# Layer 1's attention: the past state summed over normalised tokens and multiplied by the values' weights afterwards

### What is the reference?

```python
h = _layernorm(x, axis=-1) * (1 + ca) + sa
h_in = _rmsnorm(h, norm1_w)
q = (h_in @ wq).reshape(B, S, H, dqk).transpose(0, 2, 1, 3)
k = (h_in @ wk).reshape(B, S, H, dqk).transpose(0, 2, 1, 3)
v = (h_in @ wv).reshape(B, S, H, dv).transpose(0, 2, 1, 3)
o_pre = h_in @ w_og
i_pre = _soft_cap(h_in @ w_ig + b_ig).transpose(0, 2, 1)
f_pre = _soft_cap(h_in @ w_fg + b_fg).transpose(0, 2, 1)
...
logfg = jax.nn.log_sigmoid(f_pre)
Fcum = jnp.cumsum(logfg, axis=-1)
Dmat = Fcum[..., :, None] - Fcum[..., None, :] + i_pre[..., None, :]
causal = jnp.tril(jnp.ones((S, S), dtype=bool))
Dmat = jnp.where(causal, Dmat, -jnp.inf)
m = jnp.max(Dmat, axis=-1, keepdims=True)
Smat = jnp.exp(Dmat - m)
qk = jnp.einsum('bhsd,bhtd->bhst', q, k) / jnp.sqrt(jnp.float32(dqk))
C = qk * Smat
n = jnp.maximum(jnp.abs(jnp.sum(C, axis=-1, keepdims=True)), jnp.exp(-m))
h = jnp.einsum('bhst,bhtd->bhsd', C / n, v)
```

### Which lines change?

Values of the 8 chunks are no longer computed. Weighted keys (now with the inverse root once more in them) are multiplied by the normalised tokens `hx` with two columns beside them, the root and a one. The sum is transposed, scaled by the modulation and the norm's weight, and multiplied by the values' weights; the shift's part is the sum of the weighted keys times `shift_v`, a row worked out early. The two columns give the denominator and that sum of keys. The own chunk's layernorm factors and inverse root are picked by the mask out of those of all chunks, where they were computed anew. Some copies change between ACT and DVE, among them the late half's second block of `hT` (to DVE), the late keys and `qT` (to ACT), and the order of PE's list changes with them. `own_values`, `early_keys_out`, `queries_by_heads` and `own_out` stand in the diff.

```diff
-            def values(pair):
-                for c in (2 * pair, 2 * pair + 1):
-                    last = project(hT[:, :, c * P:(c + 1) * P], wkvif[:, :, KZ:], V_BANKS[pair], (c % 2) * D)
-                last.then_inc(s["v_mm"], 1)
-
             pe.wait_ge(s["ld_mod"], 48)
             mod_gates(1, [wgate1[:, k, :] for k in range(KC)], 7).then_inc(s["mod_mm"], 1)
             ln_transpose(2, 4, 0)
-            keep_warm(4, 6)
-
             pe.wait_ge(s["ld_attn"], 7 * 16)
+            pe.wait_ge(s["mod_w"], 1)
+            pe.wait_ge(s["x_ready"], TC // 2 + 1)
+            for k in range(KC):
+                last = mm(ps[0:1, 0, 0:D], modw[:, 0, k:k + 1], wkvif[:, k, KZ:], start=k == 0, stop=k == KC - 1)
+            last.then_inc(s["v_mm"], 1)
             pe.wait_ge(s["ln_h"], 9)
...
-            pe.wait_ge(s["ln_h"], 11)
+            pe.wait_ge(s["ln_h"], 10)
+            pe.wait_ge(s["own_h"], 1)
...
             pe.wait_ge(s["own_norm"], 1)
-            for b in (7, 0):
-                for k in range(KC):
-                    last = nc.tensor.transpose(ps[:, b, k * P:(k + 1) * P], xno[:, k * P:(k + 1) * P], ident[:])
+            for k in range(KC):
+                last = nc.tensor.transpose(ps[:, 0, k * P:(k + 1) * P], xno[:, k * P:(k + 1) * P], ident[:])
             last.then_inc(s["own_T"], 1)
-            values(0)
-            pe.wait_ge(s["sq_own"], KC)
-            pe.wait_ge(s["rms_sd"], 2)
-            square_sum(TC).then_inc(s["ss_mm"], 1)
-            pe.wait_ge(s["own_h"], 2 * KC)
-            pe.wait_ge(s["k_sb"], 1)
+            pe.wait_ge(s["own_h"], 1 + KC)
             project(hwo, wqo, OWN_QO_BANK).then_inc(s["v_mm"], 1)
             project(hwo, wkvif, OWN_KV_BANK).then_inc(s["v_mm"], 1)
-            values(1)
-            pe.wait_ge(s["q_sb"], 1)
-            pe.wait_ge(s["v_sb"], 1)
-            nc.tensor.transpose(ps[:, 6, 2 * P:3 * P], kk[:, TC, :], ident[:])
-            pe.wait_ge(s["k_sb"], 2)
-            nc.tensor.transpose(ps[:, 5, 3 * P:4 * P], qq[:], ident[:]).then_inc(s["own_T"], 1)
-            values(2)
+            pe.wait_ge(s["k_sb"], 1)
+            keep_warm(5, 3)
             pe.wait_ge(s["fold_ready"], 1)
             fall = ps[:, 0, 0:NK * H]
...
+            pe.wait_ge(s["q_sb"], 1)
+            nc.tensor.transpose(ps[:, 1, 0:P], kk[:, TC, :], ident[:])
+            nc.tensor.transpose(ps[:, 1, P:2 * P], qq[:], ident[:]).then_inc(s["own_T"], 1)
...
-            values(3)
-            pe.wait_ge(s["kT_ready"], 1)
+            keep_warm(3, 3)
             pe.wait_ge(s["a_ready"], 1)
-            nc.tensor.transpose(ps[0:H, 5, 0:P], amax[:], ident[:])
-            nc.tensor.transpose(ps[0:H, 5, P:2 * P], at[:, TC, :], ident[:]).then_inc(s["own_T"], 1)
-
+            nc.tensor.transpose(ps[0:H, 2, 0:P], amax[:], ident[:])
+            nc.tensor.transpose(ps[0:H, 2, P:2 * P], at[:, TC, :], ident[:]).then_inc(s["own_T"], 1)
+            pe.wait_ge(s["q_sb"], 2)
             pe.wait_ge(s["qbd_ready"], 1)
             scores(0)
-            pe.wait_ge(s["q_sb"], 3)
-            scores(1)
...
+            pe.wait_ge(s["kT_ready"], 2)
+            pe.wait_ge(s["ld_own"], 3 * 16)
+            causal_mask(0)
...
+            pe.wait_ge(s["qbd_ready"], 2)
+            scores(1)
             pe.wait_ge(s["v_ones"], 1)
-            pe.wait_ge(s["q_sb"], 5)
-            for c in range(TC):
-                if c % HC == 0:
-                    pe.wait_ge(s["ks_late" if c else "ks_ready"], 1)
-                last = mm(ps[:, 1, 0:H * VE], ks[:, c].rearrange("p h n -> p (h n)"), vext[:, c].rearrange("p h v -> p (h v)"),
-                          start=c == 0, stop=c == TC - 1)
+            for n, c in enumerate([*range(HC, TC), *range(HC)]):
+                if n % HC == 0:
+                    pe.wait_ge(s["ks_ready" if n else "ks_late"], 1)
+                last = mm(ps[:, 1, 0:D + 2], ks[:, c].rearrange("p h n -> p (h n)"), hx[:, c, :],
+                          start=n == 0, stop=n == TC - 1)
             last.then_inc(s["states_mm"], 1)
 
-            for h in range(H):
-                if h % 4 == 0:
-                    pe.wait_ge(s["pr_ready"], h // 4 + 1)
-                last = mm(ps[:, 0, P + h * VE:P + (h + 1) * VE], pr[:, h, :], vext[:, TC, h, :], start=True, stop=True)
-            last.then_inc(s["intra_mm"], 1)
...
+            def own_values(half):
+                pe.wait_ge(s["pr_ready"], half + 1)
+                for h in range(4 * half, 4 * half + 4):
+                    last = mm(ps[:, 0, P + h * VE:P + (h + 1) * VE], pr[:, h, :], vext[:, h, :], start=True, stop=True)
+                return last
+
+            own_values(0)
+            pe.wait_ge(s["m_sb"], 1)
+            nc.tensor.transpose(ps[0:1, 2, D:D + P], sums[:, D + 1:D + 2], ident[:])
+            for k in range(KC):
+                last = nc.tensor.transpose(ps[:, 2 + 4 * k, 0:P], sums[:, k * P:(k + 1) * P], ident[:])
+            last.then_inc(s["states_mm"], 1)
+            own_values(1).then_inc(s["intra_mm"], 1)
+            pe.wait_ge(s["m_sb"], 2)
             pe.wait_ge(s["sbd_ready"], 1)
+            mm(ps[:, 7, 0:D], key_sum[0:1, :], shift_v[0:1, :], start=True, stop=False)
+            for k in range(KC):
+                last = mm(ps[:, 7, 0:D], sumsT[:, k, :], wkvif[:, k, KZ:], start=False, stop=k == KC - 1)
+            last.then_inc(s["states_mm"], 1)
+            pe.wait_ge(s["sbd_ready"], 2)
             mm(ps[:, 3, P:P + H * VE], qT[:], sbd[:].rearrange("p h v -> p (h v)"), start=True, stop=True)\
...
+            root_mean_square(0, slice(0, HC))
             key_input(1, late, 0)
-            key_input(1, late, 1)
-            root_mean_square(0, slice(0, HC))
+            act.wait_ge(s["own_h"], 1)
             squares(1, late)
-            act.wait_ge(s["tile_var"], 1)
-            A(sd[:, 0:1], mv[:, 0, 1:2], ACT.Sqrt, bias=eps[:, 1:2]).then_inc(s["tile_sd"], 1)
             root_mean_square(1, slice(HC, TC))
-            act.wait_ge(s["own_T"], 1)
-            for k in range(KC):
-                A(sq[:, k, T:], ps[:, 7, k * P:(k + 1) * P], ACT.Square, bias=modc[:, 1, 0, k:k + 1],
-                  scale=modc[:, 1, 1, k:k + 1]).then_inc(s["sq_own"], 1)
-            root_mean_square(2, slice(TC, NK))
...
-            act.wait_ge(s["v_mm"], 2)
-            act.wait_ge(s["rinv_ready"], 4)
+            act.wait_ge(s["rinv_ready"], 3)
+            act.wait_ge(s["v_mm"], 3)
             A(qq[:], ps[:, OWN_QO_BANK, 0:QK], ACT.Copy, scale=rown[:, 0:1])
-            A(sg[:], ps[:, OWN_QO_BANK, QK:QK + D], ACT.Copy, scale=rown[:, 1:2])
-            act.wait_ge(s["v_sb"], 2)
-            A(kk[:, TC, :], ps[:, OWN_KV_BANK, 0:QK], ACT.Copy, scale=rinv[:, 1, TC:NK]).then_inc(s["q_sb"], 1)
+            A(kk[:, TC, :], ps[:, OWN_KV_BANK, 0:QK], ACT.Copy, scale=rinv[:, TC:NK]).then_inc(s["q_sb"], 1)
+            A(vext[:, :, 0:DV], ps[:, OWN_KV_BANK, KZ:NKV].rearrange("p (h v) -> p h v", h=H), ACT.Copy, scale=rinv[:, TC:NK])
+            act.wait_ge(s["own_T"], 2)
+            A(qT[:], ps[:, 1, P:2 * P], ACT.Copy)
+            A(kT[:], ps[:, 1, 0:P], ACT.Copy).then_inc(s["kT_ready"], 1)
             nc.scalar.preload_act_table_set("exp_and_others")
-            act.wait_ge(s["own_T"], 2)
-            A(kT[:], ps[:, 6, 2 * P:3 * P], ACT.Copy).then_inc(s["kT_ready"], 1)
-            act.wait_ge(s["q_sb"], 1)
-            values_out(1)
-            values_out(2)
-            A(sg[:], sg[:], ACT.Tanh).then_inc(s["q_sb"], 1)
-            values_out(3)
+            A(sg[:], ps[:, OWN_QO_BANK, QK:QK + D], ACT.Tanh, scale=rown[:, 1:2]).then_inc(s["q_sb"], 1)
+            for c in range(HC, TC):
+                last = A(kk[:, c, :], ps[:, 2 + c // 2, c % 2 * KZ:c % 2 * KZ + QK], ACT.Copy, scale=rsq[:, c:c + 1])
+            last.then_inc(s["kT_ready"], 1)
...
+            act.wait_ge(s["states_mm"], 1)
+            A(sums[:], ps[:, 1, 0:D + 2], ACT.Copy).then_inc(s["m_sb"], 1)
+            act.wait_ge(s["states_mm"], 2)
+            A(key_sum[0:1, :], ps[0:1, 2, D:D + P], ACT.Copy)
+            A(sumsT[:, 0, :], ps[:, 2, 0:P], ACT.Copy, scale=state_scale[:, 0:1]).then_inc(s["m_sb"], 1)
...
+            dve.wait_ge(s["ln_scale"], 6)
+            then(V.tensor_tensor(picks[:, 0:2], lnp[:], over(pre[:, 2].unsqueeze(1), [P, 2, TC]), ALU.mult))
+            V.tensor_reduce(ownp[:], picks[:, 0:2], AX_X, ALU.add)
+            dve.wait_ge(s["v_mm"], 1)
+            V.tensor_copy(shift_v[0:1, :], ps[0:1, 0, 0:D])
+            V.tensor_tensor(state_scale[:], modc[:, 1, 1, :], small1[:, 0, :], ALU.mult)
...
-            then(V.bn_stats(st[:, 0, :], xo[:]))
-            V.bn_aggr(mv[:, 0, :], st[:, 0, :]).then_inc(s["tile_var"], 1)
-            dve.wait_ge(s["tile_sd"], 1)
-            then(V.reciprocal(rs[:, 0:1], sd[:, 0:1]))
-            V.tensor_scalar(xno[:], xo[:], mv[:, 0, 0:1], rs[:, 0:1], ALU.subtract, ALU.mult).then_inc(s["own_norm"], 1)
...
+            dve.wait_ge(s["ln_T"], 6)
```

(146 more changed lines are left out.)

35 lines of the change are left out of this document (16 added, 19 removed).

### Where does the old version spend its time?

One profiled execution on the slowest core, in us unless ns is written; L12 is line 12 of the kernel. 1 busy time (PEld: TensorE's weight loads), 2 busy tenths in 40 slices (PEclk: granted clock), 3 DMA queues, 4 the chain that ended last, 5 costly groups with the idle time before them and its releaser, 6 DMA issues.

```text
span 346.0 us, 5890 instructions; the slowest of 8 cores (343.2 to 346.0 us)
## 1 busy us (share of the span) xinstructions
PE 316.2 (91%) x2245; PEld 258.3 (75%) x2245; DVE 263.9 (76%) x430; ACT 242.7 (70%) x400; POOL 176.8 (51%) x95
## 2 busy tenths in 40 slices
PE   8889998999988999979889999999887999998995
PEld 3536578978887767869778899888757877685884
DVE  0678649988999999999888899984379654714675
ACT  1785778999999899997999699754336573133311
POOL 1021104999999998899999998901000001000142
PEclk9899999999999999999999999999999998999899
DMA  6930023101021021450151220003999100000000
GB/s 144 327 98 3 1 76 51 61 32 61 33 61 63 32 66 61 151 124 2 52 159 62 63 62 2 0 3 77 324 327 325 66 0 0 3 0 0 2 2 18
DMA packets 10828, 25.87 MB, mean 75 GB/s; under 512 B 2576, under 2 KB 3216, under 8 KB 10032
## 3 DMA queue, kind: packets, MB, share of 16 engines
q1 hardware_dynamic: 10512, 25.46, 24.4%
q10 hardware_dynamic: 288, 0.03, 0.1%
HBM read 25.29 MB, written 0.20 MB: 74 GB/s over the span
## 4 chain that ended last, share of the span: by engine, by line
PE 39%; POOL 30%; issue 13%; ACT 8%; DVE 7%; DMA 3%; POOLq 0%; SPq 0%; DVEq 0%; ACTq 0%
POOL st_ring L1591 25%; PE ps L770 4%; PE ps L740 3%; PE ps L1112 3%; PE ps L720 3%; PE ps L931 3%; PE ps L587 3%; DMA wcol<-in_wcol_dram 3%; PE ps L1082 2%; PE ps L544 2%; PE ps L1037 2%; PE ps L569 2%; ACT dA_ring L1325 1%; PE ps L619 1%; PE ps L539 1%
## 5 line engine op out<-in xcount | busy, mean ns | idle before, releaser
L1591 POOL TENSOR_TENSOR st_ring<-st_ring,cbc 128x2048 f32<-128x2048 f32 x31 | 141.2, 4561 | 4.9 <-DVE st_ring L1790 3.4
L1336 ACT ACTIVATE sw<-uT,bct 128x512 f32<-128x512 f32 x120 | 85.5, 713 | 9.8 <-PE ps L720 8.1
L1325 ACT ACTIVATE dA_ring<-dt_,aneg 128x512 f32<-128x512 f32 x128 | 90.4, 711 | 0.0
L1790 DVE TENSOR_TENSOR_SCAN st_ring<-dA_ring,carry,ps 128x512 f32<-128x512 f32 x64 | 78.2, 1268 | 6.2 <-ACT dA_ring L1325 2.7
L1790 DVE TENSOR_TENSOR_SCAN st_ring<-dA_ring,ps 128x512 f32<-128x512 f32 x64 | 74.4, 1205 | 5.6 <-ACT dA_ring L1325 2.9
L720 PE MATMUL ps<-ident,sw 128*128 128x128 f32 x480 | 73.2, 275 | 5.8 <-DVE st_ring L1790 3.2
L740 PE MATMUL ps<-ident,st_ring 128*128 128x128 f32 x480 | 70.7, 274 | 2.6 <-POOL st_ring L1591 2.6
L720 PEld LDWEIGHTS ps<-ident,sw 128*128 128x128 f32 x480 | 55.2, 142 | 10.7 <-DVE st_ring L1790 6.5
L740 PEld LDWEIGHTS ps<-ident,st_ring 128*128 128x128 f32 x480 | 56.7, 143 | 8.3 <-issue 4.5
L1629 POOL TENSOR_TENSOR g<-hT,g 128x512 f16<-128x512 f32 (+1 forms) x6 | 6.7, 1117 | 46.4 <-DVE g L2139 46.4
L1620 POOL TENSOR_TENSOR ks<-kk,wkt 128x512 f32<-128x512 f32 x1 | 1.6, 1568 | 47.4 <-ACT wkt L1467 47.4
(11 more groups left out here) (349 smaller groups left out, 501.6 us busy)
## 6 DMA issues: line engine op xcount, KB each, us to landing
cbc<-c_rows SPq DMA_DIRECT2D x31, 256.0 KB, 3.2
w<-in_w_dram SPq DMA_DIRECT2D x3, 1600.0 KB, 21.6
x<-in_x_dram SPq DMA_DIRECT2D x2, 512.0 KB, 8.8
wmix<-in_win_dram SPq DMA_DIRECT2D x2, 512.0 KB, 10.7
wg<-in_wg_dram SPq DMA_DIRECT2D x1, 1024.0 KB, 7.2
wu<-in_wu_dram SPq DMA_DIRECT2D x1, 1024.0 KB, 10.3
wd<-in_wd_dram SPq DMA_DIRECT2D x1, 1024.0 KB, 13.2
dt_<-in_wcol_dram SPq DMA_DIRECT2D x1, 768.0 KB, 6.6
```

Of the source, the lines that this page charges most:

```text
L1325: A(dA_ring[:, i % (2 * EC), :], dt_[:, j, half(th)], ACT.Exp, scale=aneg[:, n, j:j + 1])\
L1336: ins = A(sw[:, k % 2, c, :], uT[:, th * HC + c, :], ACT.Copy, scale=bct[:, th * HC + c, n:n + 1])
L1591: tt(states, states, over(cbc[:, k % RING, :].unsqueeze(1), [P, EC, HT]), ALU.mult).then_inc(s["cmul_done"], 1)
L1790: V.tensor_tensor_scan(st_ring[:, r, j, :], dA_ring[:, i % (2 * EC), :], ps[:, 4 + i % 3, :], first, ALU.mult, ALU.add).then_inc(s["scan_d ...
```

### How long did it take before?

| | before |
|---|---|
| time, median of 3 runs | 349.04 us (347.58 to 360.82) |
| time of the profiled execution | 347.78 us |
| its span, slowest core | 346.0 us (cores 343.2 to 346.0) |
| granted TensorE clock, mean by core | 0.982 to 0.995 of full speed |
| PE, DVE, ACT, POOL busy | 316.2, 263.9, 242.7, 176.8 us |
| chain that ended last, by engine | PE 39%, POOL 30%, issue 13%, ACT 8%, DVE 7%, DMA 3% |

### What did the forecast say?

PE's ordered list was taken to set the end, with the gates' chain close behind. Terms: -2.0 + 2.3 - 0.5 = -0.2 us against 347.8 us, so 347.6 us, no change, range 344.5 to 351.

### Faster or slower?

Change in run time: +2.2%.

| | before | changed |
|---|---|---|
| time, undisturbed executions | 347.58, 349.04, 349.89 us | 355.78, 357.65 us |
| ratio to before | | 1.0221, 95% interval 1.0159 to 1.0283 |
| time of the profiled execution | 347.78 us | 355.78 us |
| its span, slowest core | 346.0 us | 354.0 us |
| granted TensorE clock, mean by core | 0.982 to 0.995 | 0.964 to 0.985 |

The median of all five executions of the changed kernel is 363.36 us (355.78 to 376.36), because in three of them two cores of one die ran at a lower granted clock (0.84 to 0.92); the table and all ratios leave out such executions, and any that took over 1.5% more than the kernel's fastest, while the medians take in all. The change made the kernel slower by 2.2%, about 8 us. That is clear of noise, but it rests on two executions, and the interval lies on both sides of 2%.

The account below looks back on a forecast made before the run.

Parts of the forecast that it names:

- Work taken away and work added: From the gates' sums to the product with the queries: 2.0 us gained ahead of the state's sum, 2.3 us lost behind it.
- 2.3 us given back behind it: Behind the state's sum: values' weights product 1.3 us, transposes, copies and hand-over about 0.6 us, masked copy 0.43 us.
- the gain at the start: Ahead of the state's sum: 1.5 us from dropping values on PE, 0.5 us from the gates' chain; sum starts 2.0 us earlier.
- The product with the values' weights: Behind the state's sum on PE: six passes of 0.216 us, 1.3 us in all.
- the open masked copy: Behind the state's sum: a copy of 0.43 us, so far hidden behind the own chunk's 1.71 us, now stands open.
- The clock: In the state's sum: the clock's dip cost about 2 us; a busier list ahead might avoid it, counted as 0.5 us gain.
- its strongest other side: Queries to attention's end: PE with idle gaps gets half clock, doubling about 7 us, 355 us; slower by over 2% 0.04.

### Why was the prediction wrong?

The main cause of the slowdown is TensorE's clock: the change takes away the values' matmuls, which had filled PE's list, and opens new waits on PE of 0.8 to 1.3 us, behind which the granted clock falls from 1.00 (2.4 GHz) to 0.50 (1.2 GHz). With matmuls of zeros put into three of these waits and into an old one of 0.8 us, and nothing else changed, the kernel took 350.19 us, 1.0020 of the kernel before (interval 0.9997 to 1.0044), where the change as it stands has 1.0221 (1.0159 to 1.0283). "Late keys" below are the projections of keys and gates of the last four chunks, "own projections" those of the core's own chunk, and the stage reaches from the routing's first instruction, a fixed point ahead of the change, to the last norm.

**Work taken away and work added: right in kind, 1.2 us too low.** The forecast had the state's sum start 2.0 us earlier, 2.3 us given back behind it, and so no net change from the work. With the waits filled, five cores run the stage at full clock in 71.4 us; three cores of the kernel before had no fall either and took 69.9. The forget gates' sums end 1.9 us earlier (at 33.16 us for 35.02), the way from there to the state's sum takes 0.9 us more (the second half of the scores now stands right ahead of the sum), the sum itself 0.1 us less, and the way from its end to the end of the product with the queries 2.6 us more (4.87 for 2.23). That adds up to 1.5 us more, against 0.3 forecast. The mis-sized term is the gain at the start, 1.0 us and not 2.0. The product with the values' weights takes 1.69 us by the chain (0.62 and 1.07) for the 1.3 forecast, the open masked copy 0.44 as forecast.

**The clock: the step that failed.** "I count 0.5 us of gain", on the ground that the fall of the kernel before (the state's sum in 5.47 us where 3.5 are needed) might be avoided. Falls cost the slowest core 6.7 us instead (78.1 us of stage, where full clock has 71.4). The forecast named as its strongest other side half clock from the queries to the attention's end, 355 us; the profiled execution took 355.78. It gave any slowdown of over 2% 4 chances in 100. That this number comes so near is in part luck: the first fall lies ahead of the queries, in the late keys, the half clock came in three falls and not in one stretch, and 1.5 us of the loss are work and not clock. The prediction knew that a gappier list might prolong the half clock, but it laid out no timeline of PE's waits. Done with the durations at hand, that could have shown the late keys' input ready a microsecond after PE's work ahead of it, and ACT's table load and tanh ahead of the scores.

**Where the waits come from.** Ahead of the late keys: PE needs both modulated blocks of the late half. ACT now takes the early half's root ahead of the first, for which it idles 3.5 us, and DVE does the second behind 0.7 us of picks and copies and the own chunk's sum; both end within 0.11 us of each other. With the second block back on ACT but behind the root the wait was 1.69 us and the kernel took 358.11 us (ratio 1.0245). With the root put last as well the wait was gone, the late keys ran at full clock on all cores with no matmul added, and the kernel took 352.99 us (1.0102, interval 0.9993 to 1.0210). Ahead of the scores: they are written where the output gate's projection lies, so PE waits until ACT has loaded a table and taken the tanh out of it. ACT on core 5 of the changed kernel:

```profile
284.07 1.28 ACT L1454 ACT_TABLE_LOAD   x1
285.37 0.47 ACT L1455 ACTIVATE sg<-ps,rown 128x256 f32<-128x256 f32 x1
```

Before, the gate was copied out ahead of the load, and a pair of values ran meanwhile. The page "ScalarE activation tables: per-element evaluation and per-set limits" of the Trainium skill says, under "What a function is on this engine", that functions of different sets are one load of 1283 ns apart; the trace agrees with 1.28 us.

**Which fall costs most.** With zeros ahead of the scores alone the long fall was gone and the kernel took 351.57 us, 1.0069 of the kernel before: the long fall is worth about 1.5 of the 2.2 per cent. It struck two of eight cores in the profiled execution, for some 10 us, and the time is that of the slowest of eight. The core that set the time ran gate rows, second scores and state's sum in 11.01 us where another core took 6.53. The early falls, in the late keys (3.77 us for 2.2) and the own projections (4.59 us for 2.9), are worth about the other 0.5. The waits have no such prices one by one. With zeros ahead of the late keys alone the kernel took 351.30 us, 1.0047, as much won as with those ahead of the scores (the intervals, 1.0020 to 1.0075 and 1.0043 to 1.0094, overlap), though the wait ahead of the scores stayed and one core still had the long fall. And the kernel before with a wait of 0.94 us ahead of its late keys had the fall there on six cores, lost the later one that five cores had, and took 351.22 us, 1.0037.

The Trainium skill's page "TensorE: Matmul & The Clock Gate" describes, under "HAM oscillation — how this bites in real kernels", matmul bursts that each start at half clock because PE waits for a transfer between them. It gives those waits as about 3 to 5 us. The trace agrees in direction but with shorter waits: the late keys took 3.77 us behind a wait of 1.23 us, and 2.20 us with that wait filled.

**What stays open.** Why the long fall comes on some cores and not on others, with the same waits ahead of it, is not shown, nor why no core fell behind the old wait of 1.2 us ahead of the transposes. The kernel before with zeros in its own waits was not run; by the stage at full clock (69.9 us for 71.4) it would stay ahead of the changed one by 1.5 us, which is an estimate. Nor was it tried to take the gate out of PSUM ahead of the table load, which would remove the wait ahead of the scores without zeros.

### What carries over to other kernels?

Here the matmuls that were taken off PE's list had also kept its clock up. Before such a cut, lay out PE's list without them and look for new waits of a microsecond between small matmuls. Such a wait is a risk and not a certainty, so look at the granted clock behind it; where it falls, fill the wait, or order the other engines so that it doesn't open, or else the saving is paid back at half clock. On several cores judge by the slowest: a fall that struck two cores of eight set the time of the launch. A reassociated product moves work behind the sum, where nothing hides it: count the hand-overs between engines there, not only the matmuls saved.

### What did the runs show of the hardware?

- Eight cores with one program and equal waits do not fall alike. Up to the late keys the stage's times agree within 0.04 us on all cores of the changed kernel, and then those keys take 3.8 to 4.2 us on seven cores and 2.2 on one.
- The same length of wait can pass at full clock. Behind 1.2 us ahead of the transposes no core fell in any of the eight profiled executions, and with four waits filled PE waited 1.2 us for the gates' sums, again with no fall there on any core.
- A fall can be traded for another. The kernel before with an early wait had falls there on six cores and none in the state's sum, where five had one.
- Keys and squares' sums at full clock in between did not protect the own projections: with the late keys at full clock on all cores, five still ran the projections at half clock behind a wait of 0.82 us.
